# First attention pipelined over a batch of 16: contexts by head half, projections and row halves in a new order

### Which function is being tuned?

```python
B, D, T = x.shape                       # 16, 128, 256
dk = D // 8
xt = jnp.transpose(x, (0, 2, 1))
q = xt @ Wq.T
qh = q.reshape(B, T, 8, dk).transpose(0, 2, 1, 3)
scores = scale * jnp.einsum('bhqd,bhkd->bhqk', qh, qh)
logits = (scores * cmask + (1.0 - cmask) * NEG) * rmask
attn = jax.nn.softmax(logits, axis=-1)
ctx = jnp.einsum('bhqk,bhkd->bhqd', attn, qh)
ctx = ctx.transpose(0, 2, 1, 3).reshape(B, T, D)
out = jnp.transpose(ctx @ Wo.T, (0, 2, 1))
...
# after it: a feed-forward with weights looked up in a table of 16 values, a second
# attention with 16 heads, and a routed feed-forward with 4 experts
```

### What was edited?

The contexts are divided by heads 0-3 and 4-7 (`pp`) in place of even and odd heads (`s`): the first part needs only the first four exponentials and stands ahead of the last score pair, the second stands behind it, before `max_rows`. The layout of the contexts in PD and the rows of the output weights on the host change with it. A score tile of half s now stands beside a transposed tile of half 1 - s, so the two use different rows of the array. The four projections of the next sequence stand at four places of the body (two of them were at its end), the value projection moves from the fifth pair to after the second, and the output product from the seventh pair to after the fifth. On VectorE the second half of `operands` leaves the end of the previous body for the third place of its own body, ahead of the third maximum. At the end of the stage the last contexts stand ahead of the remaining look-ups. The amount of computation is the same.

```diff
@@ -520,7 +520,7 @@
 
             def exps(b, c, s):
                 unless_first(act, S["ctx"], b)
-                act.wait_ge(S["st"], 8 * b + 2 * c + s + 1)
+                act.wait_ge(S["st"], 8 * b + 2 * c + (1 - s) + 1)
                 o = slice(s * 512, (s + 1) * 512)
                 nc.scalar.activation(probs[:, c, o], PC[:, o], ACT.Exp, scale=SCALE0).then_inc(S["ex"], 1)
 
@@ -547,19 +547,21 @@
             def body(i, par, before=True, after=True):
                 if before:
                     load_hot(i, par)
-                for c in range(2):
-                    for s in range(2):
-                        exps(i - 1, c, s)
+                exps(i - 1, 0, 1)
+                exps(i - 1, 0, 0)
+                values(i - 1, 1 - par)
+                exps(i - 1, 1, 1)
                 if after:
                     stacks(i + 1, 1 - par, 0)
+                exps(i - 1, 1, 0)
+                exps(i - 1, 2, 1)
+                if before:
+                    context_out(i - 2)
                 exps(i - 1, 2, 0)
-                values(i - 1, 1 - par)
-                exps(i - 1, 2, 1)
-                for s in range(2):
-                    exps(i - 1, 3, s)
+                exps(i - 1, 3, 1)
                 if before:
                     looked_up(i - 2)
-                    context_out(i - 2)
+                exps(i - 1, 3, 0)
                 if after:
                     stacks(i + 1, 1 - par, 1)
 
@@ -573,7 +575,7 @@
                 load_hot(c, c % 2)
             for c in range(4):
                 for s in range(2):
-                    exps(LAST, c, s)
+                    exps(LAST, c, 1 - s)
                 if c == 0:
                     values(LAST, 1)
                 if c == 1:
@@ -789,7 +791,7 @@
             def scores_T(b, par, c, s):
                 pp, kt = c // KT, c % KT
                 pe.wait_ge(S["q2"], b + 1)
-                unless_first(pe, S["ex"], 8 * b + 2 * c + s - 1)
+                unless_first(pe, S["ex"], 8 * b + 2 * c + (1 - s) - 1)
                 r = slice(64 * s, 64 * s + 64)
                 for n in range(2):
                     pr = 2 * pp + n
@@ -798,17 +800,18 @@
                              start=True, stop=True)
                 ins.then_inc(S["st"], 1)
 
-            def contexts(b, par, s):
+            def contexts(b, par, pp):
 
                 pe.wait_ge(S["vu"], b + 1)
                 unless_first(pe, S["c"], b)
-                pe.wait_ge(S["ex"], 8 * b + 8)
+                pe.wait_ge(S["ex"], 8 * b + 4 * pp + 4)
                 for kt in range(KT):
-                    for pr in range(PAIRS):
-                        o = s * 512 + (pr % 2) * T
-                        ins = mm(PD[pr * HS:(pr + 1) * HS, s * T:(s + 1) * T], vu[:, par, kt, 2 * pr + s, :],
-                                 probs[:, (pr // 2) * KT + kt, o:o + T], start=(kt == 0), stop=(kt == KT - 1))
-                if s == 1:
+                    for h in range(GROUP):
+                        s, n = h % 2, h // 2
+                        o = s * 512 + n * T
+                        ins = mm(PD[h * HS:(h + 1) * HS, pp * T:(pp + 1) * T], vu[:, par, kt, GROUP * pp + h, :],
+                                 probs[:, pp * KT + kt, o:o + T], start=(kt == 0), stop=(kt == KT - 1))
+                if pp == 1:
                     ins.then_inc(S["ctx"], 1)
 
             def look_up(c, par, parts=range(4)):
@@ -851,24 +854,43 @@
             pe.wait_ge(S["ones"], 4)
 
             def body(i, par, half, before=True, after=True):
-                for c in range(4):
-                    for s in range(2):
-                        scores(i, par, c, s)
-                        scores_T(i - 1, 1 - par, c, s)
-                        if s == 1 and before:
-                            look_up(i - 2, par, range(c, c + 1))
-                        if s == 0 and c < 2 and after:
-                            project(i + 1, 1 - par, c)
-                        if (c, s) == (2, 0):
-                            project_v(i - 1, 1 - par, half)
-                        if (c, s) == (3, 0) and before:
-                            outputs0(i - 2)
-                if after:
-                    project(i + 1, 1 - par, 2)
-                    project(i + 1, 1 - par, 3)
-                contexts(i - 1, 1 - par, 0)
+                other = 1 - par
+
+                def pair(c, s):
+                    scores(i, par, c, s)
+                    scores_T(i - 1, other, c, 1 - s)
+
+                scores(i, par, 0, 0)
+                if after:
+                    project(i + 1, other, 0)
+                scores_T(i - 1, other, 0, 1)
+                pair(0, 1)
+                project_v(i - 1, other, half)
+                pair(1, 0)
+                if before:
+                    look_up(i - 2, par, range(0, 1))
+                if after:
+                    project(i + 1, other, 1)
+                pair(1, 1)
+                if before:
+                    look_up(i - 2, par, range(1, 2))
+                pair(2, 0)
+                if before:
+                    outputs0(i - 2)
+                if after:
+                    project(i + 1, other, 2)
+                pair(2, 1)
+                if before:
+                    look_up(i - 2, par, range(2, 3))
+                pair(3, 0)
+                if before:
+                    look_up(i - 2, par, range(3, 4))
+                contexts(i - 1, other, 0)
+                pair(3, 1)
+                if after:
+                    project(i + 1, other, 3)
+                contexts(i - 1, other, 1)
                 max_rows(i)
-                contexts(i - 1, 1 - par, 1)
 
             body(1, 1, 0, before=False)
             pe.wait_ge(S["lutw"], 2)
@@ -880,16 +902,17 @@
             body(LAST, 1, U - 1, after=False)
             for c in range(4):
                 for s in range(2):
-                    scores_T(LAST, 1, c, s)
+                    scores_T(LAST, 1, c, 1 - s)
                 if c == 0:
                     project_v(LAST, 1, U - 1)
                     look_up(LAST - 1, 0)
                 if c == 1:
                     outputs0(LAST - 1)
+                if c == 2:
+                    contexts(LAST, 1, 0)
+            contexts(LAST, 1, 1)
             for c in range(LAST, LCH):
                 look_up(c, c % 2)
-            contexts(LAST, 1, 0)
-            contexts(LAST, 1, 1)
 
 
             def norm_and_router():
@@ -1180,18 +1203,14 @@
                 v.scalar_tensor_tensor(out=ks[:, par, o], in0=ks[:, par, o], scalar=cst[:, C_SK:C_SK + 1], in1=PA[:, o],
                                        op0=ALU.mult, op1=ALU.add).then_inc(S["k3"], 1)
 
-            def maxima(b, before=False, low_at=None):
-                for c in range(4):
-                    for s in range(2):
-                        dve.wait_ge(S["sa"], 8 * b + 2 * c + s + 1)
-                        if c == s == 0:
-                            unless_first(dve, S["mc"], 3 * b)
-                        v.tensor_reduce(nmax[:, c, s, :], PB[:, s * 512:(s + 1) * 512].rearrange("p (a k) -> p a k", k=T),
-                                        AX.X, ALU.max, negate=True).then_inc(S["max"], 1)
-                        if before and 2 * c + s < 3:
-                            normalise(b - 2, 2 * c + s + 1)
-                        if low_at is not None and (c, s) == (2, 0):
-                            operands(b + 1, low_at, 0)
+            def maximum(b, c, s):
+                dve.wait_ge(S["sa"], 8 * b + 2 * c + s + 1)
+                if c == s == 0:
+                    unless_first(dve, S["mc"], 3 * b)
+                v.tensor_reduce(nmax[:, c, s, :], PB[:, s * 512:(s + 1) * 512].rearrange("p (a k) -> p a k", k=T),
+                                AX.X, ALU.max, negate=True).then_inc(S["max"], 1)
+
+            def max_columns(b):
                 dve.wait_ge(S["max"], 8 * b + 8)
                 unless_first(dve, S["mt"], b)
                 cols = mcol.rearrange("p q r (s m) -> p r s q m", s=2)
@@ -1225,22 +1244,39 @@
                     unless_first(dve, S["wo"], b)
                     v.transpose(cT, cn).then_inc(S["ct"], 1)
 
-            def body(i, par, half, before=True, after=True):
+            def body(i, par, half, before=True, after=True, rest=True):
                 if before:
                     normalise(i - 2, 0)
-                maxima(i, before, 1 - par if after else None)
+                maximum(i, 0, 0)
+                if before:
+                    normalise(i - 2, 1)
+                    normalise(i - 2, 2)
+                maximum(i, 0, 1)
+                if before:
+                    normalise(i - 2, 3)
+                if rest:
+                    operands(i, par, 1)
+                maximum(i, 1, 0)
+                maximum(i, 1, 1)
+                maximum(i, 2, 0)
+                if after:
+                    operands(i + 1, 1 - par, 0)
+                maximum(i, 2, 1)
+                maximum(i, 3, 0)
```

(12 more changed lines are left out.)

### Where does the old version spend its time?

The page is one execution under the profiler, slowest core; times in us unless marked ns, Lnnn a source line. Parts: engine busy times, 40 slices in busy tenths (PEclk is TensorE's granted clock), DMA queues, the critical chain, the costliest instruction groups (busy, mean ns, idle before and its releaser), DMA issues.

```text
span 732.0 us, 15197 instructions
## 1 busy us (share of the span) xinstructions
PE 630.2 (86%) x4955; PEld 373.0 (51%) x4987; DVE 448.4 (61%) x990; ACT 313.5 (43%) x546; POOL 119.1 (16%) x145
## 2 busy tenths in 40 slices
PE   5999999999998899999468777776369999999992
PEld 2455555555554555556234444444136566666661
DVE  3788699999966334433389999998613333333330
ACT  3345364646433433234377777776012222222220
POOL 3111122121330100000000000000032323223321
PEclk9999699999966899999799999999579999999996
DMA  8734334434383000000745555553010111111110
GB/s 294 189 92 110 87 88 102 110 96 110 78 180 76 20 1 1 0 0 0 190 134 136 141 145 141 135 142 87 16 44 30 44 36 43 39 37 43 43 30 3
DMA packets 29413, 60.25 MB, mean 82 GB/s; under 512 B 5990, under 2 KB 16648, under 8 KB 26953
## 3 DMA queue, kind: packets, MB, share of 16 engines
q1 hardware_dynamic: 20626, 25.68, 11.8%
q0 software_dynamic: 6432, 18.46, 11.5%
q10 hardware_dynamic: 2328, 15.75, 9.1%
HBM read 58.75 MB, written 7.81 MB: 91 GB/s over the span
## 4 chain that ended last, share of the span: by engine, by line
PE 26%; DVE 13%; issue 7%; ACT 3%; DVEq 1%; DMA 0%; POOL 0%; POOLq 0%; ACTq 0%
PE PA L1090 7%; PE PD L1109 7%; PE PB L1090 7%; PE PC L1098 2%; DVE arena L1425 2%; DVE small L1397 1%; ACT small L652 1%; DVE ms L1351 1%; DVE newt L1319 1%; DVE rs L1325 1%; DVE newt L1322 1%; DVE small L1379 1%; DVE small L1383 1%; PE PD L1078 1%; PE PB L976 1%
## 5 line engine op out<-in xcount | busy, mean ns | idle before, releaser
L525 ACT ACTIVATE probs<-PC 128x512 f32<-128x512 f32 x128 | 75.9, 598 | 97.6 <-PE PC L796 96.5
L1189 DVE TENSOR_REDUCE nmax<-PB 128x2 f32<-128x512 f32 x128 | 85.7, 683 | 20.9 <-PE PB L784 19.0
L1571 DVE TENSOR_TENSOR probs<-PC,probs 128x1024 bf16<-128x1024 f32 x19 | 23.3, 1225 | 80.9 <-ACT probs L728 76.0
L728 ACT CAST probs<-PC 128x1024 bf16<-128x1024 f32 x19 | 19.2, 1012 | 113.7 <-PE PC L1098 95.4
L1090 PE MATMUL PA<-arena,probs 128*128 x227 | 53.7, 387 | 7.5 <-issue 3.8
L767 PE MATMUL PA<-small,wq 128*128 128x256 f32 x128 | 52.8, 499 | 7.0 <-DVE identb L1153 7.0
L1109 PE MATMUL PD<-arena,probs 128*128 x456 | 54.7, 278 | 2.5 <-issue 2.5
L784 PE MATMUL PB<-small 64*128 64x256 bf16 x256 | 52.1, 301 | 2.9 <-DVE nmax L1189 2.5
L796 PE MATMUL PC<-small 64*128 64x256 bf16 x256 | 51.7, 294 | 1.1 <-ACT probs L525 0.8
L1109 PEld LDWEIGHTS PD<-arena,probs 128*128 128x128 bf16 x456 | 44.9, 99 | 9.2 <-issue 3.3
L1090 PE MATMUL PB<-arena,probs 128*128 x210 | 48.6, 379 | 0.9
(11 more groups left out here) (193 smaller groups left out, 1177.7 us busy)
## 6 DMA issues: line engine op xcount, KB each, us to landing
arena<-idx_low ACTq DMA_DIRECT2D x15, 1024.0 KB
wst<-in_w_all SPq DMA_DIRECT2D x48, 256.0 KB, 2.7
arena<-in_w_all POOLq DMA_DIRECT2D x16, 384.0 KB, 6.4
arena<-in_idx_all SPq DMA_DIRECT2D x1, 2176.0 KB, 10.3
arena<-in_cond SPq DMA_DIRECT2D x16, 128.0 KB, 3.7
small<-in_x SPq DMA_DIRECT2D x16, 128.0 KB, 4.1
arena<-idx_low POOLq DMA_DIRECT2D x2, 1024.0 KB, 14.1
tok_r<-rows SPq DMA_DIRECT2D x1, 2048.0 KB, 14.2
```

The costliest lines, as they stand in the source:

```text
L525: nc.scalar.activation(probs[:, c, o], PC[:, o], ACT.Exp, scale=SCALE0).then_inc(S["ex"], 1)
L1189: v.tensor_reduce(nmax[:, c, s, :], PB[:, s * 512:(s + 1) * 512].rearrange("p (a k) -> p a k", k=T), AX.X, ALU.max, negate=True).then_inc( ...
L1571: v.tensor_tensor(hT_lo, PC[:], hT_hi, ALU.subtract).then_inc(S["hTl"], 1)
```

### What were the times without the change?

| what | value |
|---|---|
| times of three runs | 723.74, 727.82, 735.83 us |
| the profiled execution: its own time, and its span | 733.69 us, 732.0 us |
| TensorE, VectorE, ScalarE, GpSimd busy over the span | 86%, 61%, 43%, 16% |
| 120 to 150 us: TensorE, VectorE, ScalarE busy of 30 us | 29.98, 27.51, 15.90 us |
| 120 to 150 us: granted TensorE clock | 1.00 |
| 76 to 82 us and 208 to 214 us: granted clock, TensorE busy of 6 us | 0.50 and 0.50, 6.00 and 6.00 us |
| `max_rows` then the second half of the contexts (two TensorE groups from 122.73 us) | 0.62, 1.07 us |
| transpose `L1226`, mean of one | 437 ns |

### Faster or slower?

Run time went up by 1.2%.

The changed kernel took 734.07 us (median of 18 runs, 730.71 to 738.78) against 729.22 us for the kernel before (18 runs, 721.54 to 737.60); the ratio is 1.012, with a 95% interval of 1.009 to 1.015. By the medians it is slower by about 5 us. The profiled execution took 734.47 us with a span of 732.8 us.

What follows compares the result with a forecast made beforehand. TensorE was taken to bound the first attention, VectorE close behind; wait less overlap gave +0.2 to +0.65 us a sequence, +3 to +9 us over 14, less 1 or 2 from the last contexts: 731 us, between 717 and 743.

Steps and rivals of the forecast that it cites:

- TensorE bounds the stage: First attention, 90 to 210 us: TensorE has practically no idle time, VectorE close behind; 12.6 us a sequence.
- The gain of the row halves: Score and transposed matmuls on different rows: only two of four run together, at most 0.11 us a pair, 0.85 for eight.
- The new wait: Ahead of the fifth score tile: TensorE stops 0.6 to 1.1 us a sequence for VectorE's third maximum.
- its chain from the added maxima to the third maximum: On VectorE: 3.95 us before, 5.8 us with two operand builds and a transpose, beginning about 0.1 us after the first score tile.
- the 4.7 to 5.2 us that were said: Fifth score tile's start after the first, without the wait: 5.2 us with the value projection ahead, 4.7 if halves overlap.
- The sum: A sequence of the first attention: wait less overlap in the last four pairs, +0.2 to +0.65 us.
- the overlap in the last four pairs: Score and transposed matmuls running together behind the fifth score tile's wait: gives back 0.43 us a sequence.
- the upper end, 1.1 us: Fifth score tile: the longest stop of TensorE expected for the third maximum, 1.1 us a sequence.
- the overlap in the first four pairs: Score and transposed matmuls running together ahead of the fifth score tile: swallowed by TensorE's stop, so no gain.
- The clock: Half clock in stretches of full load: can shift the time either way by several microseconds, not in the sum.
- The last contexts: End of the first attention: their earlier place takes 1 or 2 us off the total.

### Why the prediction held the time, and where its sum was wrong

**The main cause.** The change does two things that nearly cancel. One is that the transposed score tile uses the half of the array's rows that the score tile beside it leaves free. Made alone in the kernel before, this took the time from 729 to 710.0 us (ratio 0.977). The other is the new order of the work, which takes that gain back, so that the medians went from 729.2 to 734.1 us, no further apart than an unchanged copy of the kernel before measured (733.5 us). Alone, with both tiles of a pair on one half, it took 756.6 us, 27 us more than the kernel before. The new order puts two operand builds and the last transpose of the normalisation ahead of the third maximum on VectorE, and TensorE, which waits for that maximum ahead of its fifth score tile, stands still for 1.28 us in each sequence. When three normalisation steps (1.0 us) were put behind that maximum, and the output product that needs them one pair later, the wait was 0.33 us and the changed kernel took 711.1 us in place of 734.1. Of these 23.0 us, 14 x (12.59 - 11.84) = 10.5 us are the shorter sequence; the rest, about 12 us, goes with the TensorE clock, by subtraction. The changed kernel had 11 of 15 sequences under full clock, the one with the short wait 1. (In the two traces the stage is 26.1 us shorter and the execution 21.6, so some of the gain in the stage is given back outside it.)

**TensorE bounds the stage.** This held: between 110 and 123 us it was busy 12.75 of 12.77 us in the kernel before, and with the row halves alone a sequence shortened to 11.91 us. There TensorE and VectorE are each busy for 11.4 us, and TensorE waits 0.5 us for a maximum.

**The gain of the row halves was mis-sized.** The prediction allowed at most 0.11 us for a pair (a score tile and the transposed tile beside it, four matmuls), 0.85 us a sequence, since it took TensorE to start its matmuls strictly one behind the other, so that only two of four could meet. The trace shows each score matmul starting with a transposed one, and a pair takes 0.33 us where it took 0.54, 0.21 us less. TensorE's busy time in a sequence at full clock fell from 12.70 to 11.41 us with the row halves alone and to 11.18 us in the changed kernel: 1.3 and 1.5 us, against the 0.85 allowed. The Trainium skill, TensorEngine Tiling (Array Packing), Key Properties, says that different tiles of the array can run weight loads and matmuls in parallel; by that rule, the trace agrees, at 0.33 us for four matmuls that took 0.54.

**The new wait was found, and it was undersized.** The prediction named the wait of the fifth score tile for the third maximum, with 0.6 to 1.1 us. It was 1.28 us. Two errors on VectorE cancelled: its chain from the added maxima to the third maximum took 5.3 us, not 5.8, but began 0.55 us after the first score tile, not 0.1, since the one-hot comparison ahead of it was not done. That comparison took 1.75 us where it took 1.29 in the kernel before; why is not shown. So the fifth score tile started 5.94 us after the first, as 5.8 and 0.1 had said. TensorE was ready for it after 4.66 us (136.25 to 140.91), at the low end of the 4.7 to 5.2 us that were said. From these terms the wait comes to 0.7 to 1.2 us; the prediction left the 0.1 out when it subtracted.

**The sum had the wrong sign for a sequence at full clock.** It said +0.2 to +0.65 us, the wait less 0.43 us for the overlap in the last four pairs; measured is 12.59 against 12.73 us, -0.14. Two steps failed. The overlap was the larger one: what follows the fifth score tile became 0.87 us shorter (6.65 us where it was 8.16 less the 0.64 of the value projection that moved), not 0.43. And the upper end, 1.1 us, counted the wait from TensorE's earlier arrival, and so charged again what the overlap in the first four pairs had saved. Against its place without a wait, 4.53 + 0.64 = 5.17 us, the fifth score tile came 0.77 us later. 0.77 - 0.87 gives -0.1 us, as measured.

**The clock was left out of the sum.** The prediction named it as a shift of several microseconds either way. At full clock 14 sequences are 14 x 0.14 = 2 us shorter, and the medians are 5 us apart the other way, so about 7 us come from outside the sum. The likely place is the clock, with 11 of 15 sequences under full clock against 4. The two traces can't show this amount, since that of the kernel before is of one of its longer executions; their stages took 209.4 us before and 208.4 us after. What the clock can cost in the changed kernel was measured by putting repeated matmuls where TensorE stands still: with the same full-clock sequence of 12.59 us and 1.25 us more busy time in it, the kernel took 719.7 us in place of 734.1, and thirteen sequences took 164.5 us in place of 180.9. So it is in part luck that the time landed close (731 us forecast, 734.07 measured): lost clock stood where the prediction had too small an overlap.

The Trainium skill, TensorE: Matmul & The Clock Gate, A second HAM failure mode: psum-queue depth-cycling, describes a kernel in which short idle stretches between groups of matmuls make the clock swing between its two levels and cost throughput. For the changed kernel the trace agrees: 1.28 us idle in each sequence, mean clocks of 0.78 and 0.88 in most. It is not the whole story in this kernel, as is told under what stays open.

**The last contexts.** The prediction gave their earlier place 1 to 2 us. From the last turned maxima to the first matmul of the feed-forward it took 16.0 us before (232.41 to 248.45, mean clock 0.71) and 15.7 after (231.47 to 247.17, 0.75); no gain is resolved.

**What stays open.** Idle time of TensorE is not the only thing that goes with half clock. In the kernel before one sequence ran at 0.68 of full clock with TensorE busy 17.55 of 17.55 us, and between 76 and 82 us its clock was 0.50 with TensorE busy all 6.00 us. With the new order but both tiles of a pair in one row half, 9 of 15 sequences fell, although waits were at most 0.9 us. With a stop of 1.11 us and matmuls repeated behind it, only 4 of 15 fell (734.5 us). In the three kernels that stayed up (the row halves alone, the stop filled, the stop cut to 0.33 us; at most 1 of 15 under full clock), the row halves alternate and no stop is above 0.51 us in a full-clock sequence that was looked at. What these cases have in common was not settled. It is also not shown which single move of the new order (operand builds, projections or contexts) is needed for the stop; only that taking other VectorE work out of its way, with the output product one pair later, cuts it from 1.28 to 0.33 us.

### What carries over to other kernels?

Before an instruction is put ahead of another on a second engine, add up that engine's chain to the point where the bottleneck engine waits, for the new arrival time of the bottleneck too: here 1.0 us of normalisation on VectorE moved behind one maximum, with the output product that needs it one pair later, was worth 23 us. Where matmuls use half of the array's rows, let neighbours use opposite halves; it is a change of one index and gave 19 us in 729. And compare kernels by their period at full clock and by the share of sequences at lower clock, separately: here the kernel that is shorter at full clock (12.59 against 12.73 us) was not faster on the chip.

### What did the runs show of the hardware that was not expected?

- Four matmuls of 256 columns on 64 rows each take 0.33 us when the row halves alternate and 0.54 us when they don't, though a pair was issued as two matmuls on one half and then two on the other.
- More matmul work made the kernel faster: matmuls repeated in the idle stretch, 1.25 us more busy time in each sequence, took it from 734.1 to 719.7 us, as the granted clock of the stage went from under 1.00 in 11 of 15 sequences to 1.00 in all.
- TensorE fell to half clock while fully busy: the kernel before had a sequence at clock 0.68 with 17.55 of 17.55 us busy, and between 76 and 82 us a clock of 0.50 with all 6.00 us busy. It had 4 sequences under full clock in each of two traces. With the row halves alternating and nothing else changed there were none, and four executions lay within 3 us (708.55 to 711.60) where 18 of the kernel before spread over 16.
